# Centring the expert weights on VectorE, the projections during the first sequences, and normalising two sequences inside the first layer

### What is the reference?

```python
x = L0_attn_query
x = x + 0.5 * _L0_ffn_ref(_layernorm(x), gate_w, expert_w)   # first expert layer
x = x + _L0_attn_ref(_layernorm(x), Wq, bq, Wk, bk, Wv, bv, Wo, bo)
x = x + 0.5 * _L0_ffn_ref(_layernorm(x), gate_w, expert_w)   # last expert layer

def _L0_ffn_ref(x, gate_w, expert_w):          # 8 experts, 256 x 256 each
    scores = einsum('bsh,eh->bse', x, gate_w)
    onehot = one_hot(argmax(scores, -1), 8)
    expert_out = einsum('bsh,efh->bsef', x, expert_w)
    return x + einsum('bsef,bse->bsf', expert_out, onehot)
# _L0_attn_ref: q, k, v = x @ W + b; rfft over the 1,024 tokens; the 64 frequencies of highest
# energy per head are weighted by a softmax; irfft; @ Wo + bo
```

### What was edited?

The experts are centred by VectorE before they are transposed, with one reduction, one scaling and two additions for each expert; the centring matrix is added in the same two instructions as the identity. The transposed expert is then copied straight to its place with the factor 0.5, and both the product with the centring matrix and a copy fall away. The projections are centred one a step in steps 8 to 10, in another bank of PSUM, and their raw weights are loaded earlier, behind the load of the fifth sequence. The preparation of Wo moves from step 9 to step 10. The statistics, roots and scales of the first two sequences, and the sums and differences of the first, move from the start of the spectra stage to behind pairs 58 and 65 of the first stage; the stores of these two sequences' rows move to the same stage's queue of loads.

```diff
@@ Experts
+    def centre(self, dve, e):
+        V, raw, mean = self.nc.vector, self.raw[:, e, :, :], self.mean[:, e, :]
+        dve.wait_ge(self.loaded, 16)
+        V.reduce_sum(mean, raw, AX.X).then_inc(self.summed, 1)
+        dve.wait_ge(self.summed, 2 * e + 1)
+        V.tensor_scalar(mean, mean, -1.0 / D, None, ALU.mult).then_inc(self.summed, 1)
+        dve.wait_ge(self.summed, 2 * e + 2)
+        for fb in range(KB):
+            V.scalar_tensor_tensor(out=raw[:, fb, :], in0=raw[:, fb, :], scalar=mean[:, fb:fb + 1], in1=self.w["center"][:, fb, :],
+                                   op0=ALU.add, op1=ALU.add).then_inc(self.centred, 1)
...
-    def centre(self, pe, e, ps):
...
-                self.nc.tensor.matmul(ps[k][:, 0:DS], self.w["center"][:, k2, k * P:(k + 1) * P], self.turned[e % 2][:, k2, :],
-                                      start=(k2 == 0), stop=False)
-            ins = self.nc.tensor.matmul(ps[k][:, 0:DS], self.w["ident"][:, :], self.w["center"][:, k, :], start=False, stop=True)
...
+    def place(self, act, e, ps, ps_gate):
         act.wait_ge(self.transposed, e + 1)
...
+            self.nc.scalar.activation(to, src, ACT.Copy, scale=0.5).then_inc(self.placed, 1)
@@ first_experts, SyncE
             for b in range(NX, HB + NX):
                 load(b)
+                if b == NX:
+                    setup.load_spectra(sp)
...
-            setup.load_spectra(sp)
...
+        KEEP_AT, NORM_AT = (QH + 12, QH + 15), (PH + 22, PH + 29)
...
             for q in range(QH, 2 * QH):
+                if q in KEEP_AT:
+                    norm.keep(sp, KEEP_AT.index(q))
                 quad(q)
@@ first_experts, TensorE (ScalarE alike)
-                if 0 < b <= E:
-                    experts.transpose(pe, b - 1, psX, psY[0])
                 if 1 < b <= E + 1:
-                    experts.centre(pe, b - 2, psY[1:3])
-                if b == E + 1:
+                    experts.transpose(pe, b - 2, psX, psY[0])
+                if E <= b < E + 3:
+                    setup.centre_projection(pe, b - E, psY[2])
+                if b == E + 2:
+                    pe.wait_ge(experts.placed, 2 * E)
                     setup.transpose_wo(pe, psX)
...
-                if b == FIRST:
-                    for i in range(3):
-                        setup.centre_projection(pe, i, psT[0])
                     pe.wait_ge(setup.w_split, 3)
@@ first_experts, ScalarE
             for h in range(done, PAIRS):
                 pair(h)
+                if h in NORM_AT:
+                    norm.root_of(act, NORM_AT.index(h))
+                    norm.scale_second(act, NORM_AT.index(h))
@@ first_experts, VectorE
+                if 0 < b <= E:
+                    experts.centre(dve, b - 1)
+                if E <= b < E + 3:
+                    setup.projection_low(dve, b - E, psY[2])
+            for h in range(done // 2, PAIRS):
+                finish(2 * h, 2)
+                if h in NORM_AT:
+                    b = NORM_AT.index(h)
+                    norm.statistics(dve, b)
+                    norm.scales(dve, b)
+                    if b == 0:
+                        norm.halves(dve, b)
@@ spectra_stage, VectorE (statistics, scales and halves move unchanged into the class Normalise)
-            V.memset(X[:, :, :], 0.0)
-            statistics(0)
-            scales(0)
-            halves(0)
-            statistics(1)
-            scales(1)
+            link(V.memset(X[:, :, :], 0.0))
```

More of the change, by code:

```diff
@@ L72, in constants @@
          "start": np.broadcast_to(CAP * np.arange(E), (P, E)), "slots": np.arange(SLOTS)[None, :],
-         "center": (0.5 * (np.eye(D) - 1.0 / D)).reshape(KB, P, D).transpose(1, 0, 2)}
+         "center": (np.eye(D) - 1.0 / D).reshape(KB, P, D).transpose(1, 0, 2)}
     half = {"before": p[:, None] < p[None, :], "ones": np.ones((P, P)),
@@ L217, in load_consts @@
         for k in KEPT:
-            dst = self.w[k][:, :, 0:D] if k == "center" else self.w[k][:]
-            eng.dma_start(dst, self.cst[k]).then_inc(self.consts, 16)
+            eng.dma_start(self.w[k][:], self.cst[k]).then_inc(self.consts, 16)
     def load_rest(self, eng):
@@ L309, in projection_high @@
         act.wait_ge(self.w_centred, i + 1)
-        self.nc.scalar.activation(self.w[PROJECTIONS[i]][0][:, :, :].rearrange("p k d -> p (k d)"), ps[:, :], ACT.Copy,
-                                  scale=2.0).then_inc(self.w_high, 1)
+        self.nc.scalar.copy(self.w[PROJECTIONS[i]][0][:, :, :].rearrange("p k d -> p (k d)"),
+                            ps[:, :]).then_inc(self.w_high, 1)
     def projection_low(self, dve, i, ps):
@@ L315, in projection_low @@
         dve.wait_ge(self.w_high, i + 1)
-        self.nc.vector.scalar_tensor_tensor(out=low, in0=ps[:, :], scalar=2.0, in1=high, op0=ALU.mult,
-                                            op1=ALU.subtract).then_inc(self.w_split, 1)
+        self.nc.vector.tensor_tensor(low, ps[:, :], high, ALU.subtract).then_inc(self.w_split, 1)
 class Count:
@@ L336, in __init__ @@
     def __init__(self, nc, ctx, w, raw):
[L337 to L342, removed]
+        self.nc, self.w, self.raw = nc, w, raw
+        self.mean = ctx.enter_context(nc.sbuf_tensor("expert_mean", [P, E, KB], F32))
+        self.loaded, self.summed, self.centred, self.transposed, self.placed = (
+            ctx.enter_context(nc.semaphore(f"experts_{k}")) for k in ("loaded", "summed", "centred", "transposed", "placed"))
+    def centre(self, dve, e):
[8 more added lines that the diff above has]
+                                   op0=ALU.add, op1=ALU.add).then_inc(self.centred, 1)
     def transpose(self, pe, e, ps, ps_gate):
-        if e == 0:
-            pe.wait_ge(self.loaded, 16)
+        pe.wait_ge(self.centred, KB * (e + 1))
         if e > 0:
-            pe.wait_ge(self.turned_ready, 2 * e)
+            pe.wait_ge(self.placed, 2 * e)
         for k in range(KB):
@@ L357, in transpose @@
         ins.then_inc(self.transposed, 1)
-    def centre(self, pe, e, ps):
[L360 to L364, removed]
-                self.nc.tensor.matmul(ps[k][:, 0:DS], self.w["center"][:, k2, k * P:(k + 1) * P], self.turned[e % 2][:, k2, :],
-                                      start=(k2 == 0), stop=False)
-            ins = self.nc.tensor.matmul(ps[k][:, 0:DS], self.w["ident"][:, :], self.w["center"][:, k, :], start=False, stop=True)
-        ins.then_inc(self.centred, 1)
@@ L370, in turn @@
-    def turn(self, act, e, ps, ps_gate):
-        act.wait_ge(self.transposed, e + 1)
[L372 to L381, removed]
@@ L384, in first_experts @@
-def first_experts(nc, w, cst, sent, gathered, src, by_expert, slot, results, home, x_spectra, t, xT_s, setup):
+    def place(self, act, e, ps, ps_gate):
+        act.wait_ge(self.transposed, e + 1)
+        mine = self.w["expert"][:, :, e * DS:(e + 1) * DS]
+        for to, src in ((mine[:, :, 0:D], ps[:, :].rearrange("p (k d) -> p k d", k=KB)),
+                        (mine[:, :, D:DS], ps_gate[:, 0:KB * E].rearrange("p (k e) -> p k e", k=KB))):
+            self.nc.scalar.activation(to, src, ACT.Copy, scale=0.5).then_inc(self.placed, 1)
@@ new lines, with __init__, keep, root_of @@
+class Normalise:
+    def __init__(self, nc, ctx, x, x1, gathered):
+        sb = lambda name, shape: ctx.enter_context(nc.sbuf_tensor(f"sp_{name}", shape, F32))
+        sem = lambda name: ctx.enter_context(nc.semaphore(f"norm_{name}"))
+        R = 2 * NJ
+        self.nc, self.x, self.gathered, self.n = nc, x, gathered, 0
+        self.seq = x1.rearrange("(b h p j) c -> b h p j c", b=B, h=2, j=NJ)
+        self.stats, self.mv = sb("stats", [P, R, 6]), sb("mv", [P, R, 2])
+        self.var, self.root, self.r0, self.tmp = (sb(k, [P, R]) for k in ("var", "root", "r0", "tmp"))
+        self.rstd = [sb(f"rstd{u}", [P, R]) for u in range(2)]
+        self.sd = sb("sd", [P, 2, NJ * D])
+        self.kept = [sem(f"kept{u}") for u in range(2)]
+        self.step, self.var_ready, self.root_ready, self.rstd_ready, self.scaled, self.sd_ready = (
+            sem(k) for k in ("step", "var_ready", "root_ready", "rstd_ready", "scaled", "sd_ready"))
+    def keep(self, sp, b):
+        u = b % 2
+        sp.wait_ge(self.gathered[u], 16 * 2 * NJ * (b // 2 + 1))
+        for h in range(2):
+            sp.dma_start(self.seq[b, h], self.x[u][:, h * NJ:(h + 1) * NJ, :]).then_inc(self.kept[u], 16)
+    def root_of(self, act, b):
+        act.wait_ge(self.var_ready, b + 1)
+        self.nc.scalar.activation(self.root[:, :], self.var[:, :], ACT.Sqrt).then_inc(self.root_ready, 1)
+    def scale_second(self, act, b):
+        u = b % 2
+        act.wait_ge(self.kept[u], 32 * (b // 2 + 1))
+        act.wait_ge(self.rstd_ready, b + 1)
+        for r in range(NJ, 2 * NJ):
+            self.nc.scalar.activation(self.x[u][:, r, 0:D], self.x[u][:, r, 0:D], ACT.Copy,
+                                      scale=self.rstd[u][:, r:r + 1]).then_inc(self.scaled, 1)
+    def link(self, dve, ins):
+        self.n += 1
```

(115 more changed lines are left out.)

6 lines of the change are left out of this document (removed).

### Where does the old version spend its time?

The page is one execution under the profiler, slowest core; times in us unless marked ns, Lnnn a source line. Parts: engine busy times, 40 slices in busy tenths (PEclk is TensorE's granted clock), DMA queues, the critical chain, the costliest instruction groups (busy, mean ns, idle before and its releaser), DMA issues. The chain is left out here.

```text
span 1392.6 us, 18915 instructions
## 1 busy us (share of the span) xinstructions
PE 1144.4 (82%) x5773; PEld 909.8 (65%) x5773; DVE 762.0 (55%) x2642; ACT 400.7 (29%) x856; POOL 551.8 (40%) x556
## 2 busy tenths in 40 slices
PE   6988988889958999999999706699998986399982
PEld 6888867778846767676767403467766675288872
DVE  3445445544456565656564272256465666488761
ACT  2222222222224555555555301121111110122220
POOL 1555424504023535353531000044244346277776
PEclk9977699989979999999999855799798988599996
DMA  8444767878643333333330014336345555476661
GB/s 273 150 166 143 249 199 237 267 236 287 217 148 111 95 101 98 100 98 101 97 101 3 4 49 147 80 104 169 127 124 158 143 159 187 151 225 206 212 200 69
DMA packets 127272, 208.63 MB, mean 150 GB/s; under 512 B 22716, under 2 KB 98395, under 8 KB 126310
## 3 DMA queue, kind: packets, MB, share of 16 engines
q1 hardware_dynamic: 81924, 116.71, 27.9%
q0 software_dynamic: 24960, 70.29, 14.7%
q10 hardware_dynamic: 20290, 20.43, 4.3%
HBM read 106.98 MB, written 100.15 MB: 149 GB/s over the span
## 5 line engine op out<-in xcount | busy, mean ns | idle before, releaser
L1843 POOL DMA_INDIRECT by_expert<-sy_x,slot x128 | 124.6, 973 | 283.0 <-DVE slot L1763 248.3
L990 POOL DMA_INDIRECT sp_x<-expert_rows,home x112 | 112.3, 1003 | 232.8 <-DVE sp_sd L1191 204.8
L889 POOL DMA_INDIRECT by_expert<-ffn_x,slot x128 | 124.9, 976 | 157.5 <-DVE slot L785 123.2
L1894 POOL DMA_INDIRECT out_dram<-ffn_tile x136 | 132.3, 973 | 64.4 <-DVE ffn_tile L1964 36.3
L566 PE MATMUL ffn_psY<-w_expert,ffn_tT 128*128 x576 | 144.4, 395 | 7.2 <-DVE vspec L826 7.2
L1925 PE MATMUL ffn_psY<-w_expert,ffn_tT 128*128 x544 | 132.4, 388 | 10.3 <-ACT ffn_tT L1951 10.2
L1019 PE MATMUL sp_ps<-w_fwd,sp_sd 128*128 128x256 f32 x512 | 114.7, 383 | 16.9 <-DVE sp_sd L1191 16.9
L566 PEld LDWEIGHTS ffn_psY<-w_expert,ffn_tT 128*128 128x128 f32 x576 | 106.9, 196 | 22.7 <-issue 7.6
L1019 PEld LDWEIGHTS sp_ps<-w_fwd,sp_sd 128*128 128x128 f32 x512 | 98.2, 192 | 31.4 <-DVE sp_sd L1191 17.3
L826 DVE SCALAR_TENSOR_TENSOR vspec<-ffn_psY,vspec 128x264 f32<-128x264 f32 x144 | 70.7, 492 | 84.3 <-PE ffn_psY L566 84.3
L1925 PEld LDWEIGHTS ffn_psY<-w_expert,ffn_tT 128*128 128x128 f32 x544 | 100.2, 194 | 23.1 <-issue 11.9
(11 more groups left out here) (301 smaller groups left out, 2376.0 us busy)
## 6 DMA issues: line engine op xcount, KB each, us to landing
vspec<-by_expert SPq DMA_DIRECT2D x144, 136.0 KB, 2.9
expert_rows<-vspec ACTq DMA_DIRECT2D x36, 544.0 KB, 4.2
ffn_tile<-by_expert SPq DMA_DIRECT2D x136, 136.0 KB, 2.7
x<-sp_x SPq DMA_DIRECT2D x32, 544.0 KB, 3.7
sy_x<-x SPq DMA_DIRECT2D x16, 1088.0 KB, 5.7
ffn_x<-L_attn_query_dram SPq DMA_DIRECT2D x32, 512.0 KB, 5.0
sy_kc_stage<-sy_kc_high SPq DMA_DIRECT2D x64, 64.0 KB
by_expert<-c_pad SPq DMA_DIRECT2D x3, 1088.0 KB
```

The lines of the kernel that those rows point to most:

```text
L889: pool.indirect_dma_start(out=by_expert[b // HB], out_offset=bass.IndirectOffsetOnAxis(ap=slot[:, b * R + r:b * R + r + 1], axis=0), in_=x ...
L990: pool.indirect_dma_start(out=x[u][:, r, :], out_offset=None, in_=results[2 * b // B], in_offset=bass.IndirectOffsetOnAxis(ap=home[:, at:a ...
L1843: pool.indirect_dma_start(out=by_expert, out_offset=bass.IndirectOffsetOnAxis(ap=slot[:, b * R + r:b * R + r + 1], axis=0), in_=x[u][:, r, ...
L1894: pool.indirect_dma_start(out=dst, out_offset=bass.IndirectOffsetOnAxis(ap=mine[:, ID:ID + 1].bitcast(I32), axis=0), in_=mine[:, 0:D], in_ ...
```

### What were the times without the change?

| | us |
|---|---|
| median of three runs | 1390.54 |
| lowest and highest | 1389.56, 1396.09 |
| the profiled execution | 1394.44 |
| its span in the profile | 1392.6 |

### What happened to the run time?

The kernel now needs 1.5% less time.

| | before | after |
|---|---|---|
| median, us (10 runs each) | 1391.26 | 1373.42 |
| lowest and highest, us | 1384.3, 1399.75 | 1362.09, 1381.15 |
| ratio to before, 95% interval | | 0.985 (0.9817 to 0.9883) |
| the profiled execution, us | 1394.44 | 1371.9 |
| its span, us | 1392.6 | 1370.1 |

A forecast was written before the change was run, and what follows sets the result against it. TensorE sets the pace in the expert-weight steps, with GpSimd the next limit. 23 us there plus 10 us behind make 33 us, the normalising a draw: 1357 us, likely between 1344 and 1373 us.

The forecast's parts named there:

- The centring steps: First expert layer, steps making expert weights: without centring products each of seven steps falls 3.3 us, 23 us in all.
- GpSimd's eight scatters of 10.2 us: Steps making expert weights: GpSimd becomes the next limit, so a step of about 14.1 us falls by 3.85 us at most.
- The steps behind: Behind the expert-weight steps: last expert's centring falls away, 5 us, and projections stop waiting, 5.4 us; 10 us more.
- The normalising: Moved from the spectra stage's start to behind pairs 58 and 65: taken as a draw, about 12 us against 12 to 15.
- The gain at the hand-over: The 20 us after the first stage, where TensorE worked for 3.4 us: about 12 us of that should go.
- The loss: Behind pairs 58 and 65: VectorE blocks of some 11 and 6 us stop tile finishing; 12 to 15 us of new waits.
- The way to a slower kernel: Steps stay near 13.5 us, gaining 10 us; normalising blocks cost 25 us against 12: about 1394 us; slower has 0.03.

### Why was the prediction right in its direction and too high in its gain?

The forecast was 1357 us, between 1344 and 1373 us; the median is 1373.42 us, a little above that range as it stands, and inside it by the ratio 0.985, which makes 1369.7 us of the 1390.54 us that the forecast started from. The gain in the medians is a little over half of the 33 us forecast. The main cause is TensorE's clock: without the wide centring products it stays at its lower level, the step that makes an expert's weights falls by 1.5 us instead of 3.3 us, and with wide matmuls that compute nothing put in, single steps reached 10.2 us.

The forecast summed three terms: 23 us from the steps that make the expert weights, 10 us from the steps behind them, and a draw, 12 us gained and 12 to 15 us lost, from the normalising. The lead of the changed kernel over the one before, read from the two traces at the same marks, gives 13.7, 15.9 and about -7 us. That the sum came out no worse is in part luck: the second term was too small by 6 us, in part for the reason that made the first too large.

**The centring steps: the term that was mis-sized, and by a mechanism that the forecast did not have.** It took it that with the centring products gone, 5.4 us of work in a step (from start to end they took 4.1 to 5.4 us), GpSimd's eight scatters of 10.2 us would be the limit and a step would fall by some 3.3 us. The five steps up to the eighth sequence fell from 14.3 to 12.79 us, by 1.5 us each; the other 6 us of the lead were there ahead of them. The centring products were the wide work in these steps, and ahead of them TensorE ran at the 1.2 GHz level and behind them at 2.4 GHz. Without them it stays at 1.2 GHz until the first projection in step 8, though it is busy for 57.0 of 57 us (57 to 114 us): eight transposes take 1.95 instead of 1.04 us and sixteen score matmuls 3.42 instead of 1.85 us. In the step from 86 to 100 us the centring products had taken 4.2 us (87.76 to 92.00 us), and the transposes and scores behind them 5.3 us; without the products the same transposes and scores take 10.2 us (91.46 to 101.64 us). More is lost than the products cost; the step is shorter all the same since TensorE's wait of 1.5 us for VectorE's choice of experts, 6.1 us in four steps before, is no longer met.

That the clock is the main cause of the shortfall is shown: ten wide matmuls that compute nothing, put into each step of the changed kernel, brought 1.04 and 1.85 us back and lengthened a step by 0.9 us for 4.2 us of work. That GpSimd would have been next is shown too: with such matmuls spread over the step, the steps at the high clock took 10.2 to 10.5 us, with GpSimd idle for 0.57 us at most. The whole kernel took 1373.66 us all the same, since the clock fell again and TensorE waited 4.1 us for a load of rows. The rows read ahead of the forecast had the sign: the mean of the centring matmuls, 602 and 553 ns, against 399 ns for the expert products of the same 264 columns.

The Trainium skill, in "TensorE: Matmul & The Clock Gate", Part 1, says that the low clock is the default and that activity releases it. The durations here agree on the two levels (1.95 against 1.04 us for the same eight transposes). On that page of the Trainium skill what sets the level is how busy the engine has been; here the engine, busy as the profile counts it, had no idle time for 57 us and stayed at the low level, and the measurement decides.

**The steps behind: right in kind, too small.** The forecast gave 10 us for the last expert's centring and for projections that no longer wait on each other and on a load. The lead grew from 13.7 us at the scatter of the eighth sequence to 28.0 us at the twelfth and 29.6 us at the first gather. With the projections alone put back into step 11, one behind the other, the kernel took 1384.42 us, ratio 0.9939 (0.9905 to 0.9973) against 0.985 for the change as a whole, and its first gather started 18.3 us later: the move of the projections is the largest part of the gain, with the centring changed as well (6.8 of the 18.3 us are a wait for a load that was 2.4 us in the kernel before). The term that was missed is the clock again. In step 9 a projection of 3.3 us costs nothing, since the transposes and scores behind it get some 5 us shorter (two times 1.95 to 1.04 and 3.42 to 1.85 us), and all three together make the eleventh sequence's scatter 2.2 us later than with the projections in step 11.

**The normalising: not a draw, a loss of 6 to 7 us.** The gain at the hand-over was sized well, 11.1 us for the 12 us forecast: the first transform starts 5.7 instead of 16.8 us after the last tile. The loss was forecast at 12 to 15 us, by VectorE's blocks of 11 and 6 us holding up finished tiles; it was 17 to 18 us. The blocks are shorter than forecast (8.8 and 4.8 us), and TensorE waits 5.5 us at each, 11.0 us in all. What the forecast didn't have is the clock: behind each wait it is down, and a pair takes 4.4 and the next 2.7 us instead of 2.2. What ends each wait is a tile copy of ScalarE, which stands in its queue behind a root and four scalings that wait for VectorE. The changed kernel behind pair 58:

```profile
335.39 2.70 DVE L413 BATCH_NORM_STATS2 sp_stats<-sp_x 128x6 f32<-128x256 f32 x8
...
339.01 0.21 ACT L394 ACTIVATE sp_root<-sp_var 128x8 f32<-128x8 f32 x1 [5.22 <-DVE sp_var L418]
...
340.77 1.29 ACT L401 ACTIVATE sp_x<-sp_x,sp_rstd 128x256 f32<-128x256 f32 x3
...
341.97 0.56 ACT L719 COPY ffn_tT<-ffn_psX 128x512 f32<-128x512 f32 x1
...
342.68 1.09 PE L615 MATMUL ffn_psX<-w_ident,vspec 128*128 128x128 f32 x4 [5.51 <-ACT ffn_tT L719]
343.56 3.73 PE L629 MATMUL ffn_psY<-w_expert,ffn_tT 128*128 x8
...
344.14 0.88 DVE L885 SCALAR_TENSOR_TENSOR vspec<-ffn_psY,vspec 128x264 f32<-128x264 f32 x2
...
347.08 1.06 PE L615 MATMUL ffn_psX<-w_ident,vspec 128*128 128x128 f32 x4
347.93 2.02 PE L629 MATMUL ffn_psY<-w_expert,ffn_tT 128*128 x8
```

Two waits of 5.5 us and two times 2.7 us of slow pairs make 16.4 us. ScalarE's part alone was not tested, and it is likely the smaller one: by the kernel's program a product's bank comes free when VectorE has finished the tile three before, and behind pair 58 VectorE finished its next tile only from 344.14 us on, when TensorE's wait had ended; behind pair 65 it did so at 364.06 us, and TensorE went on at 366.55 us. With the normalising put back where it was, the tail from the first gather to the last tile took 72.7 instead of 89.6 us and the kernel 1365.18 us, ratio 0.9813 (0.9759 to 0.9867). From the first gather to the first transform that is 89.6 instead of 95.3 us: the trace, not the time, shows that the move costs 5.8 us.

**The way to a slower kernel** that the forecast named, steps that stay near 13.5 us because the buffers of rows and the earlier load hold the sequences back, came half true in its number (12.79 us) and not in its cause: from 45 to 116 us of the changed kernel TensorE waits for no load, and in all for 0.6 us. It came true in its cause where the clock was held up by matmuls spread over the steps: there TensorE waited 4.1 us for the load of a sequence's rows. Which of the two, the buffers or the earlier load, was behind that wait no run tells apart.

### What carries over to other kernels?

Work that looks like pure cost on TensorE may be what holds its clock up for the thin work beside it: before taking wide matmuls out, read the same instruction's duration ahead of them and behind them, and price the step without them at the slower of the two. Wide work that must be done anyway can go where thin work follows, as the projection did in step 9. Work moved into a running pipeline is priced by every queue that it enters, here VectorE's and ScalarE's, and by the clock that falls in the wait, not by the moved work's own length.

### What did the runs show of the hardware?

TensorE's clock stayed at 1.2 GHz through a stretch without idle time. From 57 to 114 us of the changed kernel the engine turns tiles of 128 columns and multiplies 8 columns at a time between weight loads, busy for 57.0 of 57 us, and its instructions keep the durations of the low level. What stood ahead of most rises in these runs were wide products one behind the other: the centring products before the change, a projection in step 8 after it, ten matmuls of 512 columns where they were added. Wide products are not needed for a rise: with the projections put back, four transposes of 128 columns took 1.06 us at 149.62 us and four more 0.63 us at 151.45 us, and TensorE had run nothing wider than such transposes up to then, the last twelve of them in a row.

It fell again within a step: before the change the scores behind the centring ran at 2.4 GHz and the next expert's transposes, behind a wait of 1.5 us, at 1.2 GHz; in the changed kernel, behind a wait of 5.5 us, the eight product matmuls of a pair took 3.73 instead of 1.95 us. A long wait is not needed: with the extra matmuls spread over the steps it held through waits of 0.3 to 0.7 us up to 54 us and was down at 55 us, behind another wait of 0.26 us.

The clock column of a profile can mislead at the start of a span. It says 1.00 for 57 to 114 us of the changed kernel, where the durations are those of the low level; the first lower figures appear behind 114 us, in the stretch where the projections bring the clock up (114 to 129 us):

```profile
114.00:129.00 15.00, 13.01 (x73) 11.85 (x73) 13.26 (x50) 3.50 (x7) 8.14 (x8) 0.91 0.44 148
```

In the profiles of this case the stretch ahead of the first rise is shown as full speed: only durations of equal instructions tell the level there. Behind the first rise the two agree: with the matmuls spread, the column says 0.51 for 55 to 86 us, where scores take 3.42 us. The same page of the Trainium skill, "TensorE: Matmul & The Clock Gate", Part 1, warns that clock events in traces can be unreliable; here the column misleads only ahead of the first rise.
